# Gate products with swapped operands, and a last product by seven over the whole contraction

### What does this kernel compute?

```python
xn = layernorm(x)
s  = out_proj(ssm(conv(in_proj(layernorm(xn))))) + xn   # 96 channels, 16 states
act_quant(a)    = clip(round(a * 127 / max|a| per row), -128, 127) / scale
weight_quant(w) = clip(round(w / mean|w|), -1, 1) / scale      # values -1, 0, 1
bitlinear(a, w) = act_quant(a) @ weight_quant(w).T
h   = silu(bitlinear(xn, w1)) * bitlinear(xn, w3)      # 2048 x 5632
g   = silu(bitlinear(h, w2))                           # 2048 x 2048
out = x + s * g
```

### What was edited?

In the gate stage the weights become the stationary operand and the quantized x the moving one, so that a unit is 128 hidden columns x 512 tokens. The token scale then varies along the free dimension: VectorE multiplies each bank of w1 with a row of scales, and ScalarE applies silu afterwards. The maximum of |h| per token is kept by an elementwise maximum over four units, and turned and reduced at the end. PSUM gives the gate units four banks instead of six. h is stored with its hidden index on partitions and is no longer turned by DMA. The seven block products now run over the whole contraction (22 matmuls each, four of them adding up in PSUM), for eight pairs of token tiles on one half of the output columns, then on the other half; nothing partial is stored. The seven factors of w2 for the second column half are made on GpSimd in the gate stage, stored, and loaded at the switch. h is read twice, multiplied on VectorE and cast to f16 on ScalarE.

```diff
-HP = H // 4
 HL = L // 2
-NB = 6
+NB = 4
...
+P1, P2, P6, P5, P7, P3, P4 = range(1, 8)
+W_E1, W_U2, W_P5 = range(1, 4)
+W_11, W_22, W_12 = range(1, 4)
+HCH = [(0, 6), (6, 6), (12, 5), (17, 5), (22, 6), (28, 6), (34, 5), (39, 5)]
+NHC = len(HCH)
+NHS = 4
...
-            eng.wait_ge(s_ea, AORD[UNITS[k]] + 1)
+            eng.wait_ge(s_av, AORD[UNITS[k]] + 1)
...
         def load_h(n):
...
+            q, (k0, m) = HQ[n // NHC], HCH[n % NHC]
+            P = pair_of(q)
+            if n == 0:
+                sy.wait_ge(s_pc, PASS_END)
+            if n >= NHS:
+                sy.wait_ge(s_hv, n - NHS + 1)
+            if n % NHC == 0 and P % 2 == 0 and q < NP2:
+                for i in range(NG):
+                    sy.wait_ge(s_gs[i], stores_upto(i, BORD[("b", NHB - 1, 2 * P + 3)]))
+            sy.dma_start(out=hst_s(n, m).rearrange("p (k c) -> p k c", c=256),
+                         in_=dr["h_scr"][P, :, k0:k0 + m, :]).then_inc(s_hl[n % NHS], 16)
...
+        for pos, b in ((P1, 0), (P2, 2), (P6, 5), (P5, 4), (P7, 1), (P3, 3), (P4, 6)):
+            sy.wait_ge(s_mf, 7 * (NP2 - 1) + pos)
+            if pos == P1:
+                for i in range(NTS):
+                    sy.wait_ge(s_w2s[i], 16 * len(range(i, KH, NTS)))
+            sy.dma_start(out=MW[b], in_=dr["w2r_scr"][b]).then_inc(s_w2l[b], 16)
+        sy.wait_ge(s_po, 4 * NP2)
+        sy.dma_start(out=outproj_sb, in_=dr["outprojT"][:, 1024:2048]).then_inc(s_op, 16)
+        for n in range(NHC * NP2, NHP):
+            load_h(n)
...
+        for w in range(4):
+            load_x(w)
+        row_out(3)
+        for w in range(4 * NQD):
+            t, cb = final_unit(w)
+            g.wait_ge(s_ev, w + 1)
             g.dma_start(out=dr["out"][t * 128:(t + 1) * 128, cb * 512:(cb + 1) * 512],
-                        in_=xo(t)[:, cb * 512:(cb + 1) * 512]).then_inc(s_o[t % 2], 16)
-            if cb == 3 and t + 2 < NT:
-                load_x(t + 2)
+                        in_=xu(w)).then_inc(s_o[w % NXU], 16)
+            if w + 4 < 4 * NQD:
+                load_x(w + 4)
...
+        def gemm(u, c, m, hb):
+            i = UNITS[u][2]
+            o, j = (i // 4) * 8192 + c * 512, c * HB + (i % 4) * 128
+            return pe.matmul(bank(u)[:], wq_s((m, hb))[:, j:j + 128], qx[:, o:o + 512],
+                             start=(c == 0), stop=(c == NCC - 1))
...
+        def product(ps_t, lhs, rhs, first=True, last=True):
+            for c in range(KH):
+                ins = pe.matmul(ps_t[:], lhs[:, c, :], rhs[:, c * 512:(c + 1) * 512],
+                                start=(first and c == 0), stop=(last and c == KH - 1),
+                                skip_group_check=not (first and last))
+            ins.then_inc(s_mf, 1)
+        def w2_wait(q, b):
+            if q == NP2:
+                pe.wait_ge(s_w2l[b], 16)
+        for q in range(NQD):
+            Y, B, E = ps[q % 2], ps[2], ps[3]
+            pe.wait_ge(s_hv, hdone(q))
+            if q == 0:
+                pe.wait_ge(s_q2, NQ)
+                bank_wait(pe, NU)
+            elif q == 1:
+                bank_wait(pe, NU + 1)
             else:
...
+                pe.wait_ge(s_g, 4 * (q - 2) + 4)
+            if q == NP2:
+                pe.wait_ge(s_rs, 2)
+            w2_wait(q, 0)
+            product(Y, A(q, 0, 0), MB11)
+            if q == 0:
+                max_turn(3)
+                bank_wait(pe, NU + 2)
             else:
...
+                pe.wait_ge(s_dv, 3 * (q - 1) + W_11)
+            w2_wait(q, 2)
+            product(B, A(q, 0, 1), MB21)
+            if q == 0:
+                pe.wait_ge(s_t2, KH // 2)
+            w2_wait(q, 5)
+            pe.wait_ge(s_ac, 3 * q + W_E1)
+            pe.wait_ge(s_s1, q + 1)
+            product(Y, A(q, 0, 0), MT2, first=False)
+            if q == 0:
+                pe.wait_ge(s_t1, KH // 2)
+                bank_wait(pe, NU + 3)
             else:
...
+                pe.wait_ge(s_dv, 3 * (q - 1) + W_12)
+            w2_wait(q, 4)
+            pe.wait_ge(s_s0, q + 1 if q < NP2 else q)
+            product(E, A(q, 1, 0), MT1)
+            if q == 0:
+                pe.wait_ge(s_t3, KH // 2)
+            w2_wait(q, 1)
+            pe.wait_ge(s_ac, 3 * q + W_U2)
+            product(Y, SX2, MT3, first=False)
+            if q == 0:
+                pe.wait_ge(s_hc, 4)
+                pe.wait_ge(s_yl, 64)
+            if q % NP2 == 0:
+                pe.wait_ge(s_op, 16 * (q // NP2 + 1))
+            for j in range(4):
+                t, cb = final_unit(4 * q + j)
+                if q >= 1:
+                    pe.wait_ge(s_ev, 4 * (q - 1) + j + 1)
+                pe.matmul(ps[4 + j][:], yf(t // 4)[:, (t % 4) * 128:(t % 4 + 1) * 128],
+                          outproj_sb[:, (cb % 2) * 512:(cb % 2 + 1) * 512],
+                          start=True, stop=True).then_inc(s_po, 1)
+            w2_wait(q, 3)
+            pe.wait_ge(s_ac, 3 * q + W_P5)
+            pe.wait_ge(s_s3, q + 1)
+            product(E, A(q, 0, 1), MB22, first=False)
+            if q == 0:
+                pe.wait_ge(s_t4, KH // 2)
+            w2_wait(q, 6)
+            pe.wait_ge(s_dv, 3 * q + W_22)
+            product(Y, A(q, 1, 1), MT4, first=False)
...
+        def h_quant(n):
+            q, (k0, m) = HQ[n // NHC], HCH[n % NHC]
+            P = pair_of(q)
+            v.wait_ge(s_hl[n % NHS], 16 * (n // NHS + 1))
+            v.wait_ge(s_row, 16 * (P // 2 + 1))
+            v.tensor_tensor(hsi_s(n, m).rearrange("p (k c) -> p k c", c=256),
+                            hst_s(n, m).rearrange("p (k c) -> p k c", c=256),
+                            ev[:, P * 256:(P + 1) * 256].unsqueeze(1).to_broadcast([128, m, 256]),
+                            ALU.mult).then_inc(s_hq, 1)
...
+        def s_first(q):
+            if q != NP2:
+                v.wait_ge(s_hv, hdone(q))
+                if q >= 1:
+                    v.wait_ge(s_mf, 7 * (q - 1) + P7)
+                v.tensor_tensor(SX2, A(q, 0, 0), A(q, 1, 0), ALU.subtract)
+                v.drain()
+                v.tensor_tensor(A(q, 1, 0), A(q, 1, 0), A(q, 1, 1), ALU.add).then_inc(s_s0, 1)
+        def s_one(q):
+            v.wait_ge(s_mf, 7 * q + P1)
+            v.drain()
+            v.tensor_tensor(A(q, 0, 0), A(q, 1, 0), A(q, 0, 0), ALU.subtract).then_inc(s_s1, 1)
+        def s_three(q):
+            v.wait_ge(s_mf, 7 * q + P2)
+            v.drain()
+            v.tensor_tensor(A(q, 0, 1), A(q, 0, 1), A(q, 0, 0), ALU.subtract).then_inc(s_s3, 1)
+        def combine(q, k, pos, bk, i, n):
+            v.wait_ge(s_mf, 7 * q + pos)
+            v.wait_ge(s_ac, 3 * q + n)
+            v.tensor_tensor(cs(q, i), bk[:], cs(q, i), ALU.add).then_inc(s_dv, 1)
+        def final(w):
+            t, cb = final_unit(w)
+            po, x = ps[4 + w % 4], xu(w)
+            v.wait_ge(s_xo[w % NXU], 16 * (w // NXU + 1))
+            v.wait_ge(s_po, w + 1)
+            v.scalar_tensor_tensor(po[:], x, r1c(t), po[:], ALU.mult, ALU.add)
+            v.drain()
+            v.wait_ge(s_g, w + 1)
+            gw = cs(w // 4, w % 4)
+            v.scalar_tensor_tensor(gw, po[:], mr[:, t:t + 1], gw, ALU.subtract, ALU.mult)
+            v.drain()
+            v.tensor_tensor(x, x, gw, ALU.add).then_inc(s_ev, 1)
...
+            if kind == "a":
+                j = AORD[UNITS[u]]
+                ga = gslot_a(j)
+                if j == 0:
+                    v.wait_ge(s_sxl, 16)
+                if u == U_RX:
+                    v.wait_ge(s_rx, 16)
+                if ga >= NG:
+                    v.wait_ge(s_gs[ga % NG], 16 * nstore(ga))
+                v.wait_ge(s_mm, u + 1)
+                v.tensor_tensor(gs(ga), bank(u)[:], sxrow(u, t // 4), ALU.mult
+                                ).then_inc(s_av, 1)
...
-                v.drain()
-                v.tensor_reduce(hmx[:, t * NHB + hb:t * NHB + hb + 1], gs(g), AXX, ALU.max,
-                                apply_absolute_value=True).then_inc(s_hm, 1)
+                if t % 4 == 3:
+                    v.drain()
+                    h4 = sh[:, g % NG // 4 * 2048:(g % NG // 4 + 1) * 2048].rearrange(
+                        "p (a b) -> p b a", a=4)
+                    for e in range(2):
+                        c = slice(e * 256, (e + 1) * 256)
+                        mx = ps[4 + t // 4][:, c]
+                        if hb == W3FIRST:
+                            ins = v.tensor_reduce(mx, h4[:, c, :], AXX, ALU.max,
+                                                  apply_absolute_value=True)
+                        else:
+                            v.tensor_reduce(hm2[:], h4[:, c, :], AXX, ALU.max,
+                                            apply_absolute_value=True)
+                            v.drain()
+                            ins = v.tensor_tensor(mx, mx, hm2[:], ALU.max)
+                            v.drain()
+                    ins.then_inc(s_hm, 1)
...
+            s_first(q)
+            if q == 0:
+                h_scale(3)
```

(226 more changed lines are left out.)

685 lines of the change are left out of this document (270 added, 415 removed).

### Where does the old version spend its time?

How to read it: one execution, slowest core, us unless ns; L and a number is a source line. 1 busy time by engine, 2 the same in 40 slices (tenths; PEclk the granted TensorE clock), 3 DMA queues, 4 the chain that set the end, 5 groups by cost and what they waited for, 6 DMA issues and landing times.

```text
span 2119.5 us, 27720 instructions; the slowest of 8 cores (2089.8 to 2119.5 us)
## 1 busy us (share of the span) xinstructions
PE 2002.9 (94%) x9478; PEld 965.2 (46%) x9478; DVE 1130.4 (53%) x1466; ACT 892.7 (42%) x885; POOL 366.9 (17%) x383
## 2 busy tenths in 40 slices
PE   3777999999999999999999999997999999999996
PEld 3775344444444444444444444443444444444443
DVE  6997202004788765455644443497444435566655
ACT  3886676563222226575744644422121212222210
POOL 0000001000333342333310000253111110111111
PEclk8877799999999999999999999998999999999998
DMA  9998989996999989999986977847997989887762
GB/s 293 320 336 271 296 271 323 324 320 202 280 296 301 296 249 290 310 302 306 288 286 224 315 249 257 294 147 201 214 221 186 205 183 250 238 252 222 234 193 90
DMA packets 220183, 547.69 MB, mean 258 GB/s; under 512 B 114220, under 2 KB 114220, under 8 KB 180780
## 3 DMA queue, kind: packets, MB, share of 16 engines
q1 hardware_dynamic: 140476, 345.05, 55.3%
q0 software_dynamic: 33488, 116.96, 18.6%
q10 hardware_dynamic: 46080, 83.91, 11.1%
HBM read 416.33 MB, written 106.43 MB: 247 GB/s over the span
## 4 chain that ended last, share of the span: by engine, by line
PE 78%; DVE 8%; DMA 6%; DVEq 3%; issue 2%; ACT 2%; SPq 1%; ACTq 0%; POOLq 0%
PE ps L828 47%; PE ps L904 13%; PE ps L853 11%; PE ps L884 2%; DMA stg<-w2T 2%; DVEq L1125 1%; PE ps L815 1%; DMA w2q_scr<-stg 1%; DMA stg<-h_scr 1%; DVE i L939 1%; PE ps L742 1%; DVE i L924 1%; DMA stg<-w1B 1%; DMA at<-part_scr 1%; DVE sh L947 1%
## 5 line engine op out<-in xcount | busy, mean ns | idle before, releaser
L828 PE MATMUL ps<-wq,qx 128*128 128x512 fp8e4 x5536 | 1200.9, 380 | 3.5 <-DVE sh L1124 2.5
L828 PEld LDWEIGHTS ps<-wq,qx 128*128 128x128 bf16 x5536 | 542.4, 98 | 661.1 <-issue 22.2
L1282 ACT ACTIVATE i<-stg,th 128x2048 int16<-128x2048 f32 x132 | 262.3, 1998 | 246.0 <-DVE wq L1014 67.2
L1275 ACT ACTIVATE stg<-stg 128x2048 f32<-128x2048 f32 x120 | 228.9, 1913 | 64.7 <-DMA stg<-w2T 22.0
L1124 DVE TENSOR_TENSOR sh<-ps,sh 128x512 f32<-128x512 f32 x154 | 105.9, 688 | 275.8 <-PE ps L828 189.0
L1014 DVE TENSOR_SCALAR wq<-i 128x2048 fp8e4<-128x2048 int16 x88 | 115.9, 1317 | 203.4 <-ACT i L1282 202.7
L1294 ACT ACTIVATE i<-stg,hsq 128x1408 int16<-128x1408 f32 x64 | 93.7, 1463 | 193.7 <-DMA stg<-h_scr 185.1
L1371 ACT ACTIVATE sh<-ps,sx 128x512 f32<-128x512 f32 x154 | 104.5, 679 | 162.9 <-PE ps L828 114.2
L853 PE MATMUL ps<-at,qx 128*128 128x512 fp8e4 x704 | 162.2, 383 | 10.3 <-ACT at L1371 10.3
L1432 ACT ACTIVATE sh<-at,hsd 128x512 f32<-128x512 f32 x64 | 46.1, 720 | 257.6 <-DVE at L1235 257.6
L904 PE MATMUL ps<-wq,qx 128*128 128x512 fp8e4 x640 | 151.7, 384 | 0.0
(11 more groups left out here) (137 smaller groups left out, 1706.3 us busy)
## 6 DMA issues: line engine op xcount, KB each, us to landing
stg<-w2T SPq DMA_DIRECT2D x88, 1024.0 KB, 9.4
stg<-w1B SPq DMA_DIRECT2D x84, 1024.0 KB, 11.3
stg<-w3B SPq DMA_DIRECT2D x84, 1024.0 KB, 11.1
stg<-h_scr SPq DMA_DIRECT2D x64, 704.0 KB, 6.7
h_scr<-sh ACTq DMA_DIRECT2D x154, 256.0 KB, 8.2
at<-x POOLq DMA_DIRECT2D x27, 1024.0 KB, 10.3
at<-bc_scr POOLq DMA_DIRECT2D x64, 384.0 KB, 13.0
at<-part_scr POOLq DMA_DIRECT2D x16, 1024.0 KB, 7.0
```

The source lines that it names most:

```text
L828: ins = pe.matmul(bank(u)[:], qx[:, t * C + c * 128:t * C + (c + 1) * 128], wq_s((m, hb))[:, c * HB:(c + 1) * HB], start=(c == 0), stop=(c ...
L1275: sc.activation(stg_s(p), stg_s(p), AF.Abs, accum_out=mcol(p)).then_inc(s_pc, 1)
L1282: sc.activation(i16_s(n), stg_s(p), AF.Copy, scale=wscale(PIECES[p][1])).then_inc(s_pc, 1)
```

### How long did it take before?

| | before |
|---|---|
| time, median of 2 runs | 2120.78 us (2120.54 to 2121.03) |
| time of the profiled execution | 2121.29 us |
| its span, slowest core (all cores 2089.8 to 2119.5) | 2119.5 us |
| TensorE busy | 2002.9 us (94%) |
| VectorE busy | 1130.4 us (53%) |
| ScalarE busy | 892.7 us (42%) |
| GpSimd busy | 366.9 us (17%) |
| gate matmuls (the group of 5536) | 1200.9 us |
| granted TensorE clock, mean of the slowest core | 0.964 |
| read from and written to HBM | 416.33 and 106.43 MB |

### What did the forecast say?

The prediction took TensorE to bound the kernel nearly throughout. From 2121 us it took 38 us of matmuls and 25 us of recovered idle and clock, and added 12 us: 2070 us, range 2038 to 2112.

### Faster or slower?

Run time went up by 5.4%.

The changed kernel is slower: over all comparisons 1.0544 times the kernel before, 95% interval 1.0524 to 1.0565. In some executions of either kernel the cores of one die show a lower clock and take longer; all numbers here are from the others, which lie at 2234.4 to 2238.9 us against some 2120 us. The profiled execution took 2234.76 us, its slowest core spans 2233.2 us.

What follows compares the result with a forecast made beforehand.

Steps and rivals of the forecast that it cites:

- The step that failed: Gate stage: 0.69 us added per first gate, with four banks instead of six, should hide under 6.9 us per unit pair.
- The step on the matmul count: Final product: 2640 matmuls become 2464, so 176 x 0.217 = 38 us go, all on the path.
- The gain forecast for the last stage: Last 660 us: 38 us fewer matmuls and 25 us recovered idle and clock, against 12 us added.
- 12 us of new waits: Term added in the sum, 12 us; ScalarE's second-accumulation copy behind casts was put at up to 16 us in all.
- floor at full rate: Last stage: 2464 x 0.217 us plus 55 to 65 us, so 590 to 600 us against 660.
- The 25 us of recovery: Last stage: idle time at its start and the slower clock behind it were to give back 25 us.
- one start wait (10.3 us): Start of the last stage: 10.3 us idle on one group before the change; some start wait was expected to remain.
- The step on the passes: Last product, 16 passes: VectorE's 29 us fits under TensorE's 37; ScalarE's copy behind casts costs up to 1 us each.
- The other side: VectorE's longer in-order chain with four banks stalls TensorE 0.2 us a unit, 2 us a pass: about 2165 us, chance 0.09.

### Why was the prediction wrong?

The forecast was 2070 us, 2038 to 2112 us, faster by over 2%; the kernel became 5.4% slower, about 2237 us.

**Main cause.** GpSimd makes the seven w2 factors of a piece with two drains between its subtractions, and issues the piece's store right behind. The first drain of the next piece lasts until that store has landed (a median of 7.7 us after its issue), so GpSimd needs 12.3 us a piece, where it keeps up with the gate stage at one per 7.9 us without the drains. Four slots fill up, VectorE waits in its order for a slot, up to 9.0 us at a time and 79.6 us in all, and no longer empties the gate banks. With the drains alone replaced by semaphore waits, stores and subtractions untouched, the ratio fell from 1.0544 to 1.0247 (1.0195 to 1.0300), 63 us of 2121, and the two hidden blocks of the gate stage in which the factors are made, which had lost 61 us, lost none. Issuing the stores from SyncE instead gave the same (1.0245); making them in a seventh of the pieces helped little or not at all (1.0505, 1.0442 to 1.0568). This is somewhat over half of the loss.

**The step that failed: "In the gate stage an added 0.69 us per first gate, with four banks instead of six, should be hidden".** The forecast held that VectorE's one added multiplication for every second unit would vanish behind TensorE, and its sum took the gate stage as unchanged; the last gate unit began 127 us late. It priced neither GpSimd's new chain nor anything on VectorE but that multiplication. Three things broke it:

- GpSimd's drains behind its stores, 61 us, as above. GpSimd was busy 17% before and 22% after: its busy share said nothing, since the time was waiting.
- The scale row of x, stored as 2048 pieces of 4 B just ahead of the gate stage, which began at 238.4 us instead of 218.7. With the scale rows of x and of h stored in larger pieces, on top of w2 factors stored in larger pieces, it began at 217.9 us, and the wait for the first block of h shrank from 16.2 to 2.5 us. The slowest core's span fell by 21 us (by the ratios of all executions 32 us); the two kinds of row were not parted.
- The maximum over four units, two strided reductions of 1.93 us each. Left out, with the stores and rows in larger pieces, they gave 19 us (2200.5 to 2181.3 us). The forecast never counted them, though they take 154 us of VectorE, and the maxima behind them 35 us, where one reduction of 0.69 us a unit, some 121 us, had done before.

**The step on the matmul count held.** 176 of 2640 matmuls of the last product at 0.217 us, 38 us, were to go; the count is 2464, and back to back they start 0.216 us apart in both kernels.

**The gain forecast for the last stage was too large.** The sum took 38 us for the matmuls and 25 us for recovered idle time and clock off it and added 12 us of new waits, 51 us less in all. The stage shrank by 21.6 us (659.3 to 637.7). Its floor at full rate was put at 590 to 600 us. Most of what stands above it is idle time in front of the product's matmuls (L910): 35.5 us behind ScalarE's copies, of which 11.9 us once at the switch of column halves, where the h loads queue behind the loads of w2 factors. The 25 us of recovery were not worked out from rows; one start wait (10.3 us) was replaced by another, 18.3 us for the first block of h, and the clock stood at 0.96 between 1600 and 1740 us.

**The step on the passes held.** Each of the 16 passes was to lose up to 1 us, since ScalarE's copy of the second accumulation stands behind its casts; that makes 16 us, of which the sum took only 12. The trace has 7.8 us in 6 such waits, 1.3 us each at most, between 1640 and 1900 us, and 8.1 us in 6 more from 1960 us on, about 16 us, beside the 11.9 us at the switch and 7.6 us in the first pass. VectorE was busy for 114 us of the 160 between 1740 and 1900 us, under TensorE, as forecast; only its multiplications of h take 1.62 us (193.9 us over 120) where 1.5 was put.

**The other side.** The forecast's way to a slower kernel, with a chance of 9%, was VectorE's longer chain with four banks stalling TensorE in the gate stage: 2165 us. The road from VectorE to the banks was the right one, but neither part of its reason carries the loss: four banks in the kernel before cost 0.55% (1.0055), the reductions 19 us. The large share comes from an engine the forecast never looked at.

**What stays open.** Without the drains the kernel is still 2.5% slower. Rows and reductions gave 21 and 19 us with the drain waits in place; the three were not combined, and VectorE's longer chain was not tried with six banks. The last hidden block still loses 25 us without drains (27.8 to 53.0 us late). There TensorE stands idle in front of the transposes of the maxima, until ScalarE has copied them out of PSUM: 20.5 us in three waits in that run, 16.2 us in the changed kernel. It meets them in its order soon after the units they depend on; taking that away was not tried. The slower clock behind gaps (a granted clock of 0.87 between 1450 and 1600 us, where TensorE was busy for 116 of 150 us, beside 1.00 between 1740 and 1900 us, where it was busy for 155 of 160) is in all these numbers.

### What carries over to other kernels?

Where a busy engine hands work to another through a ring of slots, price the whole cycle of the slowest member, landings and drains among it, against the interval in which slots are wanted; the busy share does not show it. On GpSimd, order one's own instructions by a semaphore and not by a drain if a DMA of its own is in flight. A row that must lie along the other axis should not be stored element by element beside loads that matter; turning it on chip first may serve, which was not tried.

### What did the runs show of the hardware?

- A drain on GpSimd behind a DMA that GpSimd had just issued ended 0.08 to 0.09 us after that DMA had landed, in all 168 cases of the changed kernel's eight cores (pieces of 512 B) and in all 168 with pieces of 3584 B; with a semaphore wait in its place the next subtraction followed after 0.14 us. A first drain, with no DMA of GpSimd in flight, took 7.65 us as well, and why is open.
- 8 KB in 2048 pieces of 4 B took 26.1 us to land and held the 16 DMA engines at a share of 0.97 while 59 GB/s moved; with 128 pieces of 64 B it took 5.4 us, and 310 GB/s moved in the same 20 us.
- A reduction over four elements that lie 2048 B apart took 1930 ns for 1024 elements of a partition (1.88 ns each), a contiguous one 2286 ns for 2048 (1.12 ns each). The Trainium skill ("SBUF — State Buffer", Door 1: The DMA port swizzle) says that an access which leaves a 16-byte line pays for it; the trace agrees in direction, but the two reductions also differ in their number of results, so it does not single the stride out.
- The swapped gate products, fp8 stationary and bf16 moving, run at the rate of the old ones (bf16 stationary, fp8 moving), 187 in 40 us.
- VectorE and GpSimd can slow each other, by what runs: GpSimd's second subtraction of a piece took 2.10 us instead of 1.09 in 14 of 22 cases, each time beside a clip on VectorE, while beside VectorE's reductions and its reads of the gate banks such subtractions kept 1.09 to 1.11 us. Two subtractions of VectorE of 1024 elements took 2.86 and 3.42 us beside one of GpSimd, where the others took 1.22.
